# A decoder's attention stage with its softmax sum by a second matmul, halves divided apart, and ScalarE and VectorE in another order

## The chip, the cores and the metric

The kernel runs on one core of a Trainium2 chip. The time is the device time of one launch in microseconds. Before the change three runs took 1655.58, 1657.11 and 1658.94 us; the median is 1657.11 us. Engines are TensorE (PE; its weight loads PEld), VectorE (DVE), ScalarE (ACT), GpSimd (POOL) and SyncE (SP), which issues DMAs.

## The reference, cut to what matters

A layer has three parts, each added to its input: attention, a recurrence with cross attention, and a routed feed-forward. The change is in the first.

```python
def _L0_attn_ref(x, Wq, Wk, Wv):          # x: layernorm of (128, 64, 128)
    q = (x @ Wq.T).reshape(B, S, NH, DK).transpose(0, 2, 1, 3)   # 16 heads of 8
    k = x @ Wk.T                           # one head of keys, 8 wide
    v = x @ Wv.T                           # one head of values, 8 wide
    dist = jnp.einsum('bhqd,bkd->bhqk', q, k) * scale
    dist = jax.nn.softmax(dist, axis=-1)
    att = jnp.einsum('bhqk,bkd->bhqd', dist, v)
    return att.transpose(0, 2, 1, 3).reshape(B, S, DIM_V)
x = x + _L0_attn_ref(_layernorm(x, axis=-1), ...)
x = x + _L0_xattn_ref(_layernorm(x, axis=-1), ctx, ...)   # 64 steps of two LSTM cells
x = x + _L0_ffn_ref(_layernorm(x, axis=-1), ...)          # top 1 of 8 experts
```

## The kernel before

`X` holds all 128 sequences in SBUF as 64 pairs: one pair n is a tile of 128 tokens (two sequences of 64, one on partitions 0 to 63, the other on 64 to 127) by 128 features. The attention stage (lines 364 to 685) handles one pair after another, and each engine runs its own list of steps. A step i works on up to five pairs at once, each in another phase. The helper `run_steps` (line 435) writes steps -3 to 1 out, then a hardware loop with two steps a turn for i from 2 to 59, and then steps 60 to 64. `has(n)` leaves out what lies outside the 64 pairs. Nothing but these lists and the semaphores between them sets the order.

What happens to a pair n, with the names that the trace has:
- VectorE writes `xn`, the normalized tile. TensorE transposes it to `psK`. ScalarE copies that to `xh` as a float16 (L542), and VectorE writes the rest that float16 left out, also to `xh` (L633; called `xl` in the prediction, by its semaphore).
- TensorE multiplies by the query and key weights (`psQ`, `psK`, L452), and by the value weights (`psK`, 8 columns). ScalarE and VectorE split queries and keys again: `hq` and `hk` on ScalarE (L553, L555), `QS` and `KS` on VectorE (L663, L666). Scores go to `psSc` (L459).
- VectorE takes the maximum of each row (`pmx`, `tensor_reduce`, L642) and subtracts it (`pr`, L657). ScalarE takes the exponential in place (L563).
- TensorE transposes `pr` to `psT` (L491), ScalarE copies it to `prT` (two copies, L547). TensorE multiplies with `VB` (L520), which holds per sequence both the values and a block of ones, so that the sum for the softmax comes out of the same matmul. The result takes the first 256 columns of `psT`.
- ScalarE copies these to `pv` (L559), TensorE transposes them back into `psSc` (L486), VectorE takes the reciprocal of the sums (`rden`, L648), multiplies (`yv`, L650), and adds to `X` (L681). In the next step it takes statistics of the new tile with `bn_stats` (L623), for the layernorm of the second part.

In one step VectorE does, in this order: `bn_stats` of pair i-2, `xn` of i+3, `xl` of i+2, the maximum of i+1, reciprocal and `yv` of i-1, `pr` of i+1, `QS` and `KS` of i+2, `VB` of i+1, and `X` of i-1. TensorE begins its step with the transpose of `xn`, which waits for `VB` of the step before. ScalarE does `xh`, two `prT`, `hq`, `hk`, `pv`, and the exponential.

Of the kernel before, what the change touches and what calls it, by code (L numbers as in the profile page):

```python
# [10 lines left out]
ALU = mybir.AluOpType  # L11
ACT = mybir.ActivationFunctionType
AX = mybir.AxisListType

P = 128
# [35 lines left out]
def decoder_kernel(nc, x, ctxT, wqT, wkT, wvT, wi0T, wh0T, bi0, bh0, wi1T, wh1T, bi1, bh1,  # L51
# [4 lines left out]
    with ExitStack() as persist:  # L56
# [307 lines left out]
        with ExitStack() as c2:  # L364
# [12 lines left out]
            s2 = sb("s2", [P, 8])  # L377
            pmv = sb("pmv", [P, 2])
            st6 = sb("st6", [P, NPAIR, 6])
            mv = sb("mv", [P, NPAIR, 2])  # L380
# [7 lines left out]
            KS = sb("KS", [P, 2, P], F16)  # L388
            VB = sb("VB", [P, 2, 2, 2, 2, DK])
            pmx = sb("pmx", [P, 2, NH])  # L390
            pr = sb("pr", [P, 2, NH, 64])
            prT = sb("prT", [P, 8, P])
            pv = sb("pv", [P, 2 * P])
            rden = sb("rden", [P, NH])
# [40 lines left out]
            def run_steps(eng, step):  # L435
                for i in range(-3, 2):
                    step(i, i % 2)
                with nc.Fori(2, NPAIR - 5, 2, engines=[eng.engine], hint_back_edge=True) as i:
                    step(i, 0)
                    step(i + 1, 1)  # L440
                for i in range(NPAIR - 4, NPAIR + 1):
                    step(i, i % 2)

            with nc.Block() as block:
                @block.tensor
                def _(pe):
                    pe.wait_ge(v_c, 7)
                    pe.wait_ge(v_w2, QA + 2)
# [17 lines left out]
                    def step(i, u):  # L466
# [11 lines left out]
                        if has(i - 1):  # L478
                            n = i - 1
                            pe.wait_ge(a_o, n + 1)  # L480
                            wait(pe, v_y, n)
                            if has(i) and not has(i + 1):
                                pe.wait_ge(v_sub, i + 1)
                            for k in range(2):
                                c0 = 256 + k * P
                                mm = nc.tensor.transpose(psSc[:, 0, c0:c0 + P], pv[:, k * P:(k + 1) * P], ident[:, :])  # L486
                            mm.then_inc(p_ot, 1)
# [25 lines left out]
                        if has(i):  # L513
                            pe.wait_ge(v_vb, i + 1)
                            for half in range(2):
                                pe.wait_ge(a_pt, 2 * i + half + 1)
                                for b in range(2):
                                    c0 = half * P + 64 * b
                                    for j in range(4):
                                        mm = nc.tensor.matmul(psT[32 * j:32 * j + 32, 0, c0:c0 + 64],  # L520
                                                              VB[:, u, b, :, :, :].rearrange("p s h d -> p (s h d)"),
                                                              prT[:, 4 * half + j, 64 * b:64 * b + 64],
                                                              start=True, stop=True)
                            mm.then_inc(p_o, 1)
# [3 lines left out]
                def _(act):  # L528
                    act.wait_ge(v_st, 2 * NPAIR + 1)
                    nc.scalar.activation(sd[:, :], sd[:, :], ACT.Sqrt).then_inc(a_sd, 1)  # L530
                    act.wait_ge(v_s2, 6)
                    act.wait_ge(v_c, 7)
                    for a in range(QA + 1):
# [3 lines left out]

                    def step(i, u):
                        if has(i + 2):
                            n = i + 2  # L540
                            act.wait_ge(p_xt, n + 1)
                            nc.scalar.activation(xh[:, u, 0, :], psK[:, 0:P], ACT.Copy, scale=S).then_inc(a_xh, 1)  # L542
# [6 lines left out]
                        if has(i + 2):  # L549
# [5 lines left out]
                            nc.scalar.activation(hk[:, :], psK[:, P:2 * P], ACT.Copy, scale=lo[:, 1:2]).then_inc(a_hq, 1)  # L555
                        if has(i):
                            act.wait_ge(p_o, i + 1)
                            wait(act, p_ot, i)
                            nc.scalar.activation(pv[:, :], psT[:, 0, 0:2 * P], ACT.Copy).then_inc(a_o, 1)  # L559
                        if has(i + 1):  # L560
# [6 lines left out]
                def _(dve):  # L567
# [10 lines left out]

                    for u in range(2):
                        for b in range(2):  # L580
                            nc.vector.tensor_copy(VB[:, u, b, 1, :, :],
                                                  pm[:, :].unsqueeze(2).broadcast_to([P, 2, DK])).then_inc(v_c, 1)
                    dve.wait_ge(v_c, 7)

# [10 lines left out]
                    nc.vector.tensor_tensor(lo[:, 1:2], m4[:, 1:2], m4[:, 3:4], ALU.add).then_inc(v_c, 1)  # L595
                    dve.wait_ge(v_c, 9)
                    nc.vector.tensor_scalar(lo[:, :], lo[:, :], DOWN, None, ALU.mult).then_inc(v_s2, 1)
# [22 lines left out]
                    def step(i, u):  # L620
                        if has(i - 2):
                            dve.wait_ge(v_x1, i - 1)
                            nc.vector.bn_stats(x1_stf[:, bass.ds((i - 2) * 6, 6)],  # L623
                                               X[:, bass.ds((i - 2) * D, D)]).then_inc(v_x1st, 1)
                        if has(i + 3):
                            n = i + 3
                            wait(dve, p_xt, n - 1)
                            nc.vector.tensor_scalar(xn[:, 1 - u, :], X[:, bass.ds(n * D, D)], mvf[:, bass.ds(n * 2, 1)],
                                                    rs[:, bass.ds(n, 1)], ALU.subtract, ALU.mult).then_inc(v_xn, 1)
                        if has(i + 2):  # L630
                            n = i + 2
                            dve.wait_ge(a_xh, n + 1)
                            nc.vector.scalar_tensor_tensor(xh[:, u, 1, :], psK[:, 0:P], S, xh[:, u, 0, :],  # L633
                                                           ALU.mult, ALU.subtract).then_inc(v_xl, 1)
                        if has(i + 1):
                            n = i + 1
                            dve.wait_ge(p_s, n + 1)
                            if has(i - 1):
                                dve.wait_ge(p_ot, i)
                            sv = psSc[:, :, 0:256].rearrange("p g (a k) -> p g a k", a=QA)  # L640
                            mxv = pmx[:, 1 - u, :].rearrange("p (g a) -> p g a", g=4)
                            nc.vector.tensor_reduce(mxv, sv, AX.X, ALU.max).then_inc(v_m, 1)  # L642
                        if has(i - 1):
                            n = i - 1
                            dve.wait_ge(p_ot, n + 1)
                            po = psSc[:, 0, 256:512].rearrange("p (k s h d) -> p k s h d", s=2, h=2, d=DK)
                            rd = rden[:, :].rearrange("p (k h) -> p k h", h=2)
                            nc.vector.reciprocal(rd, po[:, :, 1, :, 0]).then_inc(v_rd, 1)  # L648
                            dve.wait_ge(v_rd, n + 1)
                            nc.vector.tensor_tensor(  # L650
                                yv[:, :, :].rearrange("p (k h) d -> p k h d", h=2), po[:, :, 0, :, :],
                                rd.unsqueeze(3).broadcast_to([P, 8, 2, DK]), ALU.mult).then_inc(v_y, 1)
                        if has(i + 1):
# [6 lines left out]
                        if has(i + 2):  # L660
                            n = i + 2
                            dve.wait_ge(a_hq, 2 * n + 1)
                            nc.vector.scalar_tensor_tensor(QS[:, u, :], psQ[:, :], DOWN, hq[:, :],  # L663
                                                           ALU.mult, ALU.subtract)
                            dve.wait_ge(a_hq, 2 * n + 2)
                            nc.vector.scalar_tensor_tensor(KS[:, u, :], psK[:, P:2 * P], DOWN, hk[:, :],  # L666
                                                           ALU.mult, ALU.subtract).then_inc(v_qs, 1)
                        if has(i + 1):
# [3 lines left out]
                            nc.vector.tensor_tensor(  # L672
                                VB[:, 1 - u, :, 0, :, :],
                                psK[:, 256:272].rearrange("p (b d) -> p b d", b=2).unsqueeze(2).broadcast_to([P, 2, 2, DK]),
                                pmv[:, :].unsqueeze(1).unsqueeze(3).broadcast_to([P, 2, 2, DK]),
                                ALU.mult).then_inc(v_vb, 1)
                        if has(i - 1):
                            n = i - 1
                            dve.wait_ge(v_y, n + 1)
                            xrow = X[:, bass.ds(n * D, D)].rearrange("p (a g d) -> p a g d", a=QA, g=4)  # L680
# [1037 lines left out]
```

## Time and profile before

| | before |
|---|---|
| median of 3 runs | 1657.11 us |
| profiled execution | 1655.58 us |
| its span | 1653.8 us |
| mean granted TensorE clock | 0.94 |
| TensorE matmuls busy | 1386.3 us (84%) |
| VectorE busy | 1153.2 us (70%) |
| ScalarE busy | 739.3 us (45%) |

The attention stage begins to work on pairs at about 106 us and ends at about 445 us. Behind it come a short transposing stage, the 64 time steps of the recurrence, and from about 1450 us on the feed-forward. A share of the whole span says little about one stage, so the rows further down are of stretches. In a line of the timeline the first number is the start in us from the start of the span, the second the duration (of several instructions together where `xN` says so), then come engine, line, operation, what is written `<-` what is read, and in brackets the idle time of the engine ahead of it with what ended it. Instructions of one engine can overlap slightly, so the step is best counted from start to start.

### The profile page before, as it was taken

What the parts mean: (1) busy time and instruction counts of PE and PEld (TensorE: products, weight loads), DVE (VectorE), ACT (ScalarE), POOL (GpSimd) and SP (SyncE); (2) the same over time, 40 slices, a digit from 0 to 9 for tenths busy, and PEclk for the clock granted to TensorE, in tenths of its full rate; (3) what the DMA queues carried; (4) which work ended last, traced back from release to release, by engine and by line L of the source; (5) the groups of instructions that cost most, each with busy time, mean ns of one, the idle gap of its engine ahead of it and who ended that gap; (6) DMA issues with size and microseconds to landing.
All of it is one profiled execution on the core that took longest, in us unless ns stands there. A gap on an engine that the chain in (4) does not pass through costs nothing. (4 is left out here: it accounts for less than half of the span.)

```text
span 1653.8 us, 86075 instructions
## 1 busy us (share of the span) xinstructions
PE 1386.3 (84%) x34396; PEld 1208.9 (73%) x34397; DVE 1153.2 (70%) x4637; ACT 739.3 (45%) x2083; POOL 402.2 (24%) x1130
## 2 busy tenths in 40 slices
PE   1627777777558999999999999999999999399997
PEld 1426666666438998888888888888888889266665
DVE  5879999999765676667666776667666766445444
ACT  2427777777423444444444444444444434133332
POOL 0000000000010233333333333333333333223333
PEclk9759999999858999999999999999999999689999
DMA  7000000000243000000000000000000000122221
GB/s 242 1 1 1 0 0 0 0 0 0 63 121 111 12 18 14 14 14 14 14 14 11 14 14 14 14 14 14 14 14 11 14 14 15 47 82 74 74 72 42
DMA packets 42140, 50.64 MB, mean 31 GB/s; under 512 B 5674, under 2 KB 33836, under 8 KB 41800
## 3 DMA queue, kind: packets, MB, share of 16 engines
q1 hardware_dynamic: 35376, 34.98, 7.2%
q0 software_dynamic: 5376, 12.66, 2.2%
q10 hardware_dynamic: 1304, 1.86, 0.3%
q8 instruction: 55, 0.90, 0.2%
q14 instruction: 29, 0.24, 0.1%
HBM read 30.52 MB, written 19.48 MB: 30 GB/s over the span
## 5 line engine op out<-in xcount | busy, mean ns | idle before, releaser
L1053 PE MATMUL sc_ab<-h_a,KH 128*128 128x48 f16 (+2 forms) x4096 | 124.4, 183 | 5.1 <-issue 2.4
L1053 PE MATMUL sc_ab<-h_b,KH 128*128 128x48 f16 (+2 forms) x4096 | 123.0, 183 | 0.0
L1053 PEld LDWEIGHTS sc_ab<-h_a,KH 128*128 128x128 f16 x4096 | 113.5, 96 | 9.6 <-issue 2.5
L980 PE MATMUL z_a<-h_a,WL 128*128 128x64 f16 x2304 | 112.9, 194 | 7.8 <-DVE h_a L1382 1.9
L1103 PEld LDWEIGHTS mx_ab<-pmv_b,VH 128*128 128x128 f16 x4096 | 107.0, 96 | 16.2 <-DVE pmv_b L1433 16.2
L980 PE MATMUL z_b<-h_b,WL 128*128 128x64 f16 x2304 | 112.6, 194 | 6.9 <-DVE h_b L1390 2.8
L1103 PE MATMUL mx_ab<-pmv_b,VH 128*128 128x16 f16 x4096 | 112.9, 169 | 5.2 <-DVE pmv_b L1433 0.4
L1181 POOL MEMSET upper<- 128x128 f16 x1 | 0.2, 205 | 478.3 <-POOLq L66 478.3
L1126 ACT ACTIVATE gt_a<-z_a,sc 128x256 f32<-128x256 f32 x128 | 60.8, 475 | 119.1 <-PE z_a L980 119.1
L1103 PEld LDWEIGHTS mx_ab<-pmv_a,VH 128*128 128x128 f16 x4096 | 112.0, 97 | 2.0 <-DVE pmv_a L1433 1.0
L1103 PE MATMUL mx_ab<-pmv_a,VH 128*128 128x16 f16 x4096 | 112.3, 169 | 1.3 <-issue 0.9
L1053 PEld LDWEIGHTS sc_ab<-h_b,KH 128*128 128x128 f16 x4096 | 113.3, 96 | 0.0
L1126 ACT ACTIVATE gt_b<-z_b,sc 128x256 f32<-128x256 f32 x128 | 60.8, 475 | 116.7 <-PE z_b L980 116.7
L472 PE MATMUL psK<-ident,xn 128*128 128x128 f32 x64 | 20.6, 322 | 109.3 <-DVE VB L672 82.9
L1660 DVE TENSOR_TENSOR hb<-psH,b_sb 128x512 f32<-128x512 f32 x72 | 49.8, 692 | 88.4 <-PE psH L1593 77.6
L1570 POOL DMA_INDIRECT out<-ys,xr x72 | 70.8, 983 | 141.2 <-DVE ys L1672 140.3
L980 PEld LDWEIGHTS z_a<-h_a,WL 128*128 128x128 f16 x2304 | 85.4, 98 | 24.6 <-DVE h_a L1390 11.9
L1607 PEld LDWEIGHTS psY<-X,hT 128*128 128x128 f32 x576 | 76.1, 193 | 34.2 <-issue 34.2
L980 PEld LDWEIGHTS z_b<-h_b,WL 128*128 128x128 f16 x2304 | 85.3, 97 | 20.1 <-DVE h_b L1390 14.1
L547 ACT ACTIVATE prT<-psT 128x512 f32<-128x512 f32 x128 | 70.6, 595 | 59.1 <-PE psT L491 59.1
L472 PEld LDWEIGHTS psK<-ident,xn 128*128 128x128 f32 x64 | 9.0, 140 | 118.7 <-issue 80.2
L1252 POOL DMA_INDIRECT sorted_x<-TOK,slot x64 | 70.3, 1099 | 48.5 <-DVE a_a L1450 23.6
(297 smaller groups left out, 3762.8 us busy)
## 6 DMA issues: line engine op xcount, KB each, us to landing
xr<-sorted_x SPq DMA_DIRECT2D x72, 129.0 KB, 2.1
XT<-in_ctxT SPq DMA_DIRECT2D x1, 4096.0 KB, 13.3
x_scratch<-X SPq DMA_DIRECT2D x1, 4096.0 KB, 16.1
x1r<-x_scratch SPq DMA_DIRECT2D x64, 64.0 KB, 1.8
X<-in_w SPq DMA_DIRECT2D x1, 2048.0 KB, 8.8
b_sb<-in_b SPq DMA_DIRECT2D x1, 2048.0 KB, 21.7
sorted_x<-zt SPq DMA_DIRECT2D x12, 129.0 KB, 9.5
out<-ys,xr POOLq DMA_INDIRECT x72, 2.4
```

The source lines that it names most:

```text
L472: nc.tensor.transpose(psK[:, 0:P], xn[:, u, :], ident[:, :]).then_inc(p_xt, 1)
L547: nc.scalar.activation(prT[:, 4 * k:4 * k + 4, :].rearrange("p n t -> p (n t)"), psT[:, k, :], ACT.Copy).then_inc(a_pt, 1)
L980: mm = nc.tensor.matmul(q.z[layer][:, j * GB:(j + 1) * GB], WL[:, blk + j, w, :], mov[m], start=False, stop=False, skip_group_check=True)
L1053: mm = nc.tensor.matmul(A.S[:, WIDE * n:WIDE * n + streamed(n)], KH[:, k, pair * P:(pair + 1) * P], A.h[1][:, 2 * n:2 * n + streamed(n) // ...
L1103: mm = nc.tensor.matmul(A.M[:, WIDE * n:WIDE * (n + 1)], VH[:, k, pair, :], A.pm[:, 2 * n:2 * n + WIDE // 2, :].rearrange("p b k -> p (b k)"),
L1126: nc.scalar.activation(L.gt[l][:, :, :].rearrange("p g b -> p (g b)"), L.z[l][:, 0:4 * GB], ACT.Tanh, scale=sc[:, I0 + l:I0 + l + 1]).then ...
L1181: pool.memset(upper[:, :], 1.0).then_inc(g_c, 1)
L1252: pool.indirect_dma_start(xs_dram, bass.IndirectOffsetOnAxis(slot[:, u:u + 1], 0), TOK[:, u, :], None).then_inc(d_sc[u], 16)
L1570: pool.indirect_dma_start(out_rows, bass.IndirectOffsetOnAxis(xr[:, u, AT_ROW:].bitcast(U32), 0), ys[:, u % 4, :], None, bounds_check=last ...
L1607: mm = nc.tensor.matmul(psY[:, u, 0:P], hT[:, u, c, :], w2_sb[:, bass.ds(col + c * P, P)], start=(c == 0), stop=(c == FC - 1))
L1660: nc.vector.tensor_tensor(hb[:, u, :], psH[:, u, :], b1_sb[:, bass.ds(col, FF)], ALU.add).then_inc(v_hb, 1)
```

## The change

- `VB` loses its block of ones. The ones lie in a tile `ob` of their own, written once. For each of the two halves of `prT` TensorE now does four matmuls with `VB` and four with `ob`, each over all 128 columns; before there were four for each of the two sequences, over 64 columns. Both sequences' values are in the weights, so the result has twice the width (512 columns of `psT`), of which the crossed halves are not used.
- The `pv` copy has 512 columns, and there are four transposes back. VectorE takes reciprocal and `yv` for each sequence in an instruction of its own, on 64 partitions.
- ScalarE copies `pv` at the start of the next step, ahead of `xh`. VectorE begins a step with `xl`, then `xn` (which now has the wait for `v_x1` too), then `bn_stats`. `KS` comes ahead of `QS`, with one wait for both.
- The hardware loop is made without the hint for its back edge.

```diff
@@ run_steps
-                with nc.Fori(2, NPAIR - 5, 2, engines=[eng.engine], hint_back_edge=True) as i:
+                with eng.Fori(2, NPAIR - 5, 2) as i:
@@ tensor
-                            wait(pe, v_y, n)
+                            wait(pe, v_y, 2 * n)
...
-                            for k in range(2):
-                                c0 = 256 + k * P
-                                mm = nc.tensor.transpose(psSc[:, 0, c0:c0 + P], pv[:, k * P:(k + 1) * P], ident[:, :])
+                            for k in range(4):
+                                c0 = 256 + k % 2 * P
+                                mm = nc.tensor.transpose(psSc[:, k // 2, c0:c0 + P], pv[:, k * P:(k + 1) * P], ident[:, :])
...
-                                for b in range(2):
-                                    c0 = half * P + 64 * b
+                                for w, c0 in ((VB[:, u, :, :, :], 0), (ob[:, :, :, :], 256)):
                                     for j in range(4):
-                                        mm = nc.tensor.matmul(psT[32 * j:32 * j + 32, 0, c0:c0 + 64],
-                                                              VB[:, u, b, :, :, :].rearrange("p s h d -> p (s h d)"),
-                                                              prT[:, 4 * half + j, 64 * b:64 * b + 64],
+                                        mm = nc.tensor.matmul(psT[32 * j:32 * j + 32, 0, c0 + half * P:c0 + (half + 1) * P],
+                                                              w.rearrange("p a b d -> p (a b d)"), prT[:, 4 * half + j, :],
                                                               start=True, stop=True)
@@ scalar
                     def step(i, u):
+                        if has(i - 1):
+                            n = i - 1
+                            act.wait_ge(p_o, n + 1)
+                            wait(act, p_ot, n)
+                            nc.scalar.activation(pv[:, :], psT[:, 0, :], ACT.Copy).then_inc(a_o, 1)
...
-                        if has(i):
-                            act.wait_ge(p_o, i + 1)
-                            wait(act, p_ot, i)
-                            nc.scalar.activation(pv[:, :], psT[:, 0, 0:2 * P], ACT.Copy).then_inc(a_o, 1)
@@ vector
-                    for u in range(2):
-                        for b in range(2):
-                            nc.vector.tensor_copy(VB[:, u, b, 1, :, :],
-                                                  pm[:, :].unsqueeze(2).broadcast_to([P, 2, DK])).then_inc(v_c, 1)
+                    for b in range(2):
+                        nc.vector.tensor_copy(ob[:, b, :, :], pm[:, :].unsqueeze(2).broadcast_to([P, 2, DK])).then_inc(v_c, 1)
...
-                            nc.vector.reciprocal(rd, po[:, :, 1, :, 0]).then_inc(v_rd, 1)
-                            dve.wait_ge(v_rd, n + 1)
...
+                            for b in range(2):
+                                q = slice(64 * b, 64 * b + 64)
+                                nc.vector.reciprocal(
+                                    rden[q, :].rearrange("p (k h) -> p k h", h=2),
+                                    psSc[q, 1, 256:512].rearrange("p (k b h d) -> p k b h d", b=2, h=2, d=DK)[:, :, b, :, 0]
+                                ).then_inc(v_rd, 1)
+                            dve.wait_ge(v_rd, 2 * n + 2)
+                            for b in range(2):
...
+                                    ALU.mult).then_inc(v_y, 1)
```

On VectorE, the second step of a turn of the loop stood so before, from the update of `X` that ends the first step (`L48`, `ISA` and `REGISTER_ALU` are register work of the sequencer, `xh` here is `xl`):

```order
L681 TENSOR_TENSOR X<-X,yv 128x128
L623 ISA
L623 BN_STATS x_st<-X 128x6
L628 ISA x2
L628 TENSOR_SCALAR xn<-X,mv,rs 128x128
L633 SCALAR_TENSOR_TENSOR xh<-psK,xh 128x128
L639 REGISTER_ALU
L642 TENSOR_REDUCE pmx<-psSc 128x16
L648 RECIPROCAL rden<-psSc 128x16
L650 TENSOR_TENSOR yv<-psSc,rden 128x128
L48 REGISTER_ALU
L657 TENSOR_TENSOR pr<-psSc,pmx 128x1024
```

And so it stands with the change, at the same place:

```order
L687 TENSOR_TENSOR X<-X,yv 128x128
L621 REGISTER_ALU
L622 SCALAR_TENSOR_TENSOR xh<-psK,xh 128x128
L628 ISA x2
L628 TENSOR_SCALAR xn<-X,mv,rs 128x128
L633 ISA
L633 BN_STATS x_st<-X 128x6
L639 REGISTER_ALU
L642 TENSOR_REDUCE pmx<-psSc 128x16
L648 RECIPROCAL rden<-psSc 64x16 x2
L652 REGISTER_ALU
L655 TENSOR_TENSOR yv<-psSc,rden 64x128 x2
```

`xl` has moved from third place to directly behind `X`, and reciprocal and `yv` are two each, on 64 partitions.

On ScalarE the second step of a turn stood so before, from the exponential of the first step (`pr<-pr`):

```order
L563 ACTIVATE pr<-pr,s 128x1024
L541 REGISTER_ALU
L542 ACTIVATE xh<-psK 128x128
L546 ISA
L547 ACTIVATE prT<-psT 128x512
L546 REGISTER_ALU
L547 ACTIVATE prT<-psT 128x512
L553 ACTIVATE hq<-psQ,lo 128x512
L555 ACTIVATE hk<-psK,lo 128x128
L559 ACTIVATE pv<-psT 128x256
```

With the change:

```order
L563 ACTIVATE pr<-pr,s 128x1024
L540 REGISTER_ALU
L542 ACTIVATE pv<-psT 128x512
L545 REGISTER_ALU
L546 ACTIVATE xh<-psK 128x128
L550 ISA
L551 ACTIVATE prT<-psT 128x512
L550 REGISTER_ALU
L551 ACTIVATE prT<-psT 128x512
L557 ACTIVATE hq<-psQ,lo 128x512
```

The `pv` copy now stands between the exponential and `xh`, and is twice as wide.

## Rows read from the trace of the kernel before

**Rows 1.** Busy time of each engine by stretch, for the steady part of the attention stage.

```profile
core 0: us, PE busy (x) PEld busy (x) DVE busy (x) ACT busy (x) POOL busy (x), PEclk, DMA share, GB/s
126.00:436.00 310.00, 227.51 (x6229) 199.46 (x6230) 284.38 (x668) 225.91 (x426) 0.00 (x0) 0.96 0.00 0
```

**Rows 2.** Waits from 130 to 430 us: total us, times, longest us.

```profile
PE psK L472 <- DVE VB L672: 79.1, 59, 1.6
...
DVE x_st L623 <- DVE X L681: 7.3, 28, 0.3
```

**Rows 3.** Timeline, VectorE's instructions of one step and the next reduces.

```profile
150.73 1.21 DVE L657 TENSOR_TENSOR pr<-psSc,pmx 128x1024 f32<-128x1024 f32 x1
...
151.86 0.68 DVE L663 SCALAR_TENSOR_TENSOR QS<-psQ,hq 128x512 f16<-128x512 f32 x1
...
152.46 0.28 DVE L666 SCALAR_TENSOR_TENSOR KS<-psK,hk 128x128 f16<-128x128 f32 x1
152.66 0.18 DVE L672 TENSOR_TENSOR VB<-psK,pmv 128x32 f32<-128x32 f32 x1
152.76 0.28 DVE L681 TENSOR_TENSOR X<-X,yv 128x128 f32 x1
...
153.18 0.29 DVE L623 BATCH_NORM_STATS2 x_st<-X  x1
...
153.46 0.35 DVE L628 TENSOR_SCALAR xn<-X,mv,rs 128x128 f32 x1
...
153.72 0.28 DVE L633 SCALAR_TENSOR_TENSOR xh<-psK,xh 128x128 f16<-128x128 f32 x1
...
153.95 1.23 DVE L642 TENSOR_REDUCE pmx<-psSc 128x16 f32<-128x1024 f32 x1
...
155.09 0.25 DVE L648 RECIPROCAL rden<-psSc 128x16 f32<-128x16 f32 x1
...
155.37 0.29 DVE L650 TENSOR_TENSOR yv<-psSc,rden 128x128 f32<-128x128 f32 x1
...
155.58 1.21 DVE L657 TENSOR_TENSOR pr<-psSc,pmx 128x1024 f32<-128x1024 f32 x1
...
163.80 1.23 DVE L642 TENSOR_REDUCE pmx<-psSc 128x16 f32<-128x1024 f32 x1
```

**Rows 4.** Timeline, ScalarE and TensorE in the same step.

```profile
149.31 1.08 ACT L547 ACTIVATE prT<-psT 128x512 f32<-128x512 f32 x2 [0.79 <-PE psT L491]
...
150.77 0.65 PE L520 MATMUL psT<-prT,VB 128*32 128x64 f32 x32
...
151.25 0.36 ACT L555 ACTIVATE hk<-psK,lo 128x128 f16<-128x128 f32 x1
...
151.98 1.15 ACT L563 ACTIVATE pr<-pr,s 128x1024 f32<-128x1024 f32 x1
...
152.98 0.30 PE L472 MATMUL psK<-ident,xn 128*128 128x128 f32 x1 [1.55 <-DVE VB L672]
...
153.32 0.28 ACT L542 ACTIVATE xh<-psK 128x128 f16<-128x128 f32 x1 [0.19 <-PE psK L472]
...
153.47 0.44 PE L486 MATMUL psSc<-ident,pv 128*128 128x128 f32 x2
```

**Rows 5.** Timeline, the first exponential and the copy behind it.

```profile
116.83 1.15 ACT L563 ACTIVATE pr<-pr,s 128x1024 f32<-128x1024 f32 x1
117.88 0.26 ACT L542 ACTIVATE xh<-psK 128x128 f16<-128x128 f32 x1
```

**Rows 6.** Timeline of the recurrence, reciprocals on 128 and on 64 partitions.

```profile
701.57 0.16 DVE L1362 RECIPROCAL TOK<-smt 128x1 f32<-128x1 f32 x1
...
703.79 0.15 DVE L1416 RECIPROCAL r_a<-sum_a 64x1 f32<-64x1 f32 x1
```

**Rows 7.** Timeline of the feed-forward loop, weight loads in mid turn and at the back edge.

```profile
1529.35 0.14 PEld L1584 LDWEIGHTS psX<-ident,xr 128*128 128x128 f32 x1 [0.28 <-issue]
...
1532.61 0.14 PEld L1584 LDWEIGHTS psX<-ident,xr 128*128 128x128 f32 x1 [0.91 <-issue]
```

More of the change, by code:

```diff
@@ L378, in decoder_kernel @@
             pmv = sb("pmv", [P, 2])
+            ob = sb("ob", [P, 2, 2, DK])
             st6 = sb("st6", [P, NPAIR, 6])
@@ L388, in decoder_kernel @@
             KS = sb("KS", [P, 2, P], F16)
-            VB = sb("VB", [P, 2, 2, 2, 2, DK])
+            VB = sb("VB", [P, 2, 2, 2, DK])
             pmx = sb("pmx", [P, 2, NH])
@@ L392, in decoder_kernel @@
             prT = sb("prT", [P, 8, P])
-            pv = sb("pv", [P, 2 * P])
+            pv = sb("pv", [P, 512])
             rden = sb("rden", [P, NH])
@@ L446, in _ @@
                 def _(pe):
-                    pe.wait_ge(v_c, 7)
+                    pe.wait_ge(v_c, 5)
                     pe.wait_ge(v_w2, QA + 2)
@@ L531, in _ @@
                     act.wait_ge(v_s2, 6)
-                    act.wait_ge(v_c, 7)
+                    act.wait_ge(v_c, 5)
                     for a in range(QA + 1):
@@ L577, in _ @@
                                             AX.XY, ALU.add).then_inc(v_c, 1)
-                    for u in range(2):
-                        for b in range(2):
-                            nc.vector.tensor_copy(VB[:, u, b, 1, :, :],
-                                                  pm[:, :].unsqueeze(2).broadcast_to([P, 2, DK])).then_inc(v_c, 1)
-                    dve.wait_ge(v_c, 7)
+                    for b in range(2):
+                        nc.vector.tensor_copy(ob[:, b, :, :], pm[:, :].unsqueeze(2).broadcast_to([P, 2, DK])).then_inc(v_c, 1)
+                    dve.wait_ge(v_c, 5)
                     nc.vector.tensor_scalar(s2[:, 5:8], pw[:, 5:8], 2.0 ** -13, None, ALU.mult).then_inc(v_s2, 1)
@@ L595, in _ @@
                     nc.vector.tensor_tensor(lo[:, 1:2], m4[:, 1:2], m4[:, 3:4], ALU.add).then_inc(v_c, 1)
-                    dve.wait_ge(v_c, 9)
+                    dve.wait_ge(v_c, 7)
                     nc.vector.tensor_scalar(lo[:, :], lo[:, :], DOWN, None, ALU.mult).then_inc(v_s2, 1)
@@ L620, in step @@
                     def step(i, u):
[L621 to L629, printed above, removed]
                         if has(i + 2):
@@ L634, in step @@
                                                            ALU.mult, ALU.subtract).then_inc(v_xl, 1)
+                        if has(i + 3):
+                            n = i + 3
+                            wait(dve, p_xt, n - 1)
+                            wait(dve, v_x1, i - 1)
+                            nc.vector.tensor_scalar(xn[:, 1 - u, :], X[:, bass.ds(n * D, D)], mvf[:, bass.ds(n * 2, 1)],
+                                                    rs[:, bass.ds(n, 1)], ALU.subtract, ALU.mult).then_inc(v_xn, 1)
+                        if has(i - 2):
+                            if not has(i + 3):
+                                dve.wait_ge(v_x1, i - 1)
+                            nc.vector.bn_stats(x1_stf[:, bass.ds((i - 2) * 6, 6)],
+                                               X[:, bass.ds((i - 2) * D, D)]).then_inc(v_x1st, 1)
                         if has(i + 1):
@@ L645, in step @@
                             dve.wait_ge(p_ot, n + 1)
-                            po = psSc[:, 0, 256:512].rearrange("p (k s h d) -> p k s h d", s=2, h=2, d=DK)
-                            rd = rden[:, :].rearrange("p (k h) -> p k h", h=2)
-                            nc.vector.reciprocal(rd, po[:, :, 1, :, 0]).then_inc(v_rd, 1)
-                            dve.wait_ge(v_rd, n + 1)
-                            nc.vector.tensor_tensor(
-                                yv[:, :, :].rearrange("p (k h) d -> p k h d", h=2), po[:, :, 0, :, :],
-                                rd.unsqueeze(3).broadcast_to([P, 8, 2, DK]), ALU.mult).then_inc(v_y, 1)
+                            for b in range(2):
[6 more added lines that the diff above has]
+                            for b in range(2):
+                                q = slice(64 * b, 64 * b + 64)
+                                nc.vector.tensor_tensor(
+                                    yv[q, :, :].rearrange("p (k h) d -> p k h d", h=2),
+                                    psSc[q, 0, 256:512].rearrange("p (k b h d) -> p k b h d", b=2, h=2, d=DK)[:, :, b, :, :],
+                                    rden[q, :].rearrange("p (k h) -> p k h", h=2).unsqueeze(3).broadcast_to([64, 8, 2, DK]),
+                                    ALU.mult).then_inc(v_y, 1)
                         if has(i + 1):
@@ L661, in step @@
                             n = i + 2
-                            dve.wait_ge(a_hq, 2 * n + 1)
-                            nc.vector.scalar_tensor_tensor(QS[:, u, :], psQ[:, :], DOWN, hq[:, :],
-                                                           ALU.mult, ALU.subtract)
                             dve.wait_ge(a_hq, 2 * n + 2)
                             nc.vector.scalar_tensor_tensor(KS[:, u, :], psK[:, P:2 * P], DOWN, hk[:, :],
+                                                           ALU.mult, ALU.subtract)
+                            nc.vector.scalar_tensor_tensor(QS[:, u, :], psQ[:, :], DOWN, hq[:, :],
                                                            ALU.mult, ALU.subtract).then_inc(v_qs, 1)
@@ L672, in step @@
                             nc.vector.tensor_tensor(
-                                VB[:, 1 - u, :, 0, :, :],
+                                VB[:, 1 - u, :, :, :],
                                 psK[:, 256:272].rearrange("p (b d) -> p b d", b=2).unsqueeze(2).broadcast_to([P, 2, 2, DK]),
@@ L678, in step @@
                             n = i - 1
-                            dve.wait_ge(v_y, n + 1)
+                            dve.wait_ge(v_y, 2 * n + 2)
                             xrow = X[:, bass.ds(n * D, D)].rearrange("p (a g d) -> p a g d", a=QA, g=4)
```

## The prediction

> **What bounds the kernel now.** I read the table of busy time by stretch first. In the attention stage [rows 1] 310 us hold 284.4 us of VectorE work (92%), 227.5 us of TensorE and 225.9 us of ScalarE, at a granted clock of 0.96. The list of waits for nearly the same stretch comes next: TensorE waits 79.1 us for VectorE's `VB`, in 59 of the some 61 steps, while VectorE's largest wait is one for itself, 7.3 us in 28 times, where `bn_stats` waits for the update of `X` [rows 2]. So VectorE sets the pace and the others wait for it.
>
> The timeline gives the step. Two `tensor_reduce` that stand two steps apart start at 153.95 and 163.80 us, which is 4.93 us a step [rows 3]. Between the starts of VectorE's instructions I count: reduce to reciprocal 1.14 (153.95 to 155.09), reciprocal to `yv` 0.28, `yv` to `pr` 0.21, `pr` to `QS` 1.13, `QS` to `KS` 0.60, `KS` to `VB` 0.20, `VB` to `X` 0.10, `X` to `bn_stats` 0.42, then `xn` 0.28, `xl` (the second write of `xh`) 0.26, and reduce 0.23. That is 4.85, one of the two kinds of step; the pair makes 9.85. Only 0.14 us of it is idle: from the end of `X` (152.76 + 0.28) to `bn_stats` at 153.18. Everything that ScalarE and TensorE do for the next `xl` is hidden behind `X`, `bn_stats` and `xn`: the transpose and the `xh` copy run from 152.98 to 153.60, and `xl` starts at 153.72 [rows 3, 4].
>
> **The order of the step, counted from the start of `pr`.** This is the main term. The change puts `xl` directly behind `X`, with `xn` and `bn_stats` after it, and on ScalarE it puts the `pv` copy between the exponential and the `xh` copy. So all that stands between `pr` and `xl` is now one chain across two engines:
> - `pr` to the exponential: 1.25 (150.73 to 151.98) [rows 3, 4];
> - exponential to the next ScalarE instruction: 1.05. Where nothing else was awaited, the copy behind the exponential started at 117.88, after a start at 116.83 [rows 5];
> - the `pv` copy is now 128x512 from PSUM to f32, the form of the `prT` copies. Two of them take 1.08 us [rows 4]; one alone takes 0.60 (1.08 less the 0.48 between their starts), so 0.48 to the next start;
> - the `xh` copy 0.28 [rows 4], and a hand-over of 0.04, as from the end of `pr` (150.73 + 1.21) to the exponential.
>
> Together 3.10. `X` still starts at 2.03 (152.76 less 150.73): `KS` and `QS` change places and together take the same time, so I cost that at nothing. It waits for both copies now; `hk` ends at 151.61, 0.25 us before VectorE is free for it [rows 3, 4], and that cover grows when the step does. `X` ends at 2.31, and VectorE is idle for 0.79 us until `xl`. The other road to `xl`, through the transpose, is ready earlier: `VB` at 1.93, transpose 0.32 behind it (152.98), 0.34 more until `xh` (153.32), 0.28 and 0.04, which is 2.91.
>
> Then `xn`, `bn_stats` and the reduce. Their three spacings in the old order were 0.28, 0.26 and 0.23; I keep their sum, 0.77, so the reduce starts at 3.87. The wait of `xn` for `v_x1` is met long before. The reduce also waits for the transposes of `pv`. `pv` ends at 1.25 + 1.05 + 0.60 = 2.90; two transposes took 0.44 [rows 4], one more takes at most another 0.15, so four end by 2.90 + 0.04 + 0.74 = 3.68, still ahead of 3.87. If the clock is low there this cover is gone, and it costs a few tenths in such a step.
>
> **The halves.** The reciprocal and `yv` become two instructions each, on partitions 0 to 63 and 64 to 127, with the same elements on each partition. Half the partitions don't halve the time: a reciprocal on 64 partitions took 0.15 us where one on 128 took 0.16 [rows 6]. So this adds one reciprocal and one `yv` to each step. The bounds are how they overlap. Neighbours on the same partitions start 0.08 before the end of the one ahead (`KS`, 0.28 long, to `VB` in 0.20). The reciprocal and `yv`, where the second waits for the first, stand 0.03 apart. No row shows neighbours on different partitions. I take the dearer end for the first half to the second and for `yv` to `pr`, since that pair has the operands in question: 0.28 (second reciprocal) + 0.28 (`yv`) + 0.32 (second `yv`) + 0.32 (`pr`) = 1.20. The cheap end is 0.17 + 0.28 + 0.21 + 0.21 = 0.87.
>
> The Trainium skill (VectorE: DVE Perf Modes, section on two Vector instructions with no wait between them) says that an instruction whose input or output starts in another quarter of the partitions than the last one's is held until all earlier ones have finished. By that rule the dearer end is right; by the overlap of `KS` and `VB` alone it would be the cheap one, 0.33 us a step less. No row of the kernel before can show it.
>
> **The sum.** Step after: 3.10 + 0.77 + 1.14 + 1.20 = 6.21 us, against 4.93, so 1.28 more. Steps with all parts in them are those with i from 1 to 60, 60 of them: 76.8 us.
>
> **TensorE.** It has 0.65 us for the product with `VB` now [rows 4]. The 32 matmuls become 32 with 128 columns each instead of 64, so between nothing and another 0.65; `pv` needs 0.15 to 0.30 more for its two extra transposes. At the end of a step TensorE waits for `VB` some 1.3 us (79.1 in 59 times) [rows 2], and the step gets 1.28 us longer, so at full clock both are hidden; if they weren't, at most 0.95 us would appear in a step. At the lower of its two levels (1.2 against 2.4 GHz) they are not hidden in full. A mean granted clock of 0.96 over 310 us [rows 1] is 25 us at half clock; a stage a quarter longer has 6 us more of that, in which TensorE does 3 us less work. I add 2. The dropped waits of `bn_stats` (7.3 us) are already in the new sum. Two fewer copies ahead of the stage are worth under 0.5 us.
>
> **The loop.** The back edge loses its hint, 28 times on each of three engines. The last stage has such a loop: TensorE's weight load was idle 0.91 us at the back edge and 0.28 in other turns, so 0.63 [rows 7]. Here TensorE waits for `VB` at that point, VectorE is idle 0.79 us between `X` and `xl`, and ScalarE's queue has an exponential of 1.15 us running. I take nothing. The other end is that ScalarE only turns back when the exponential is over: 0.63 to 0.91 us in 28 turns, 18 to 25 us.
>
> The Trainium skill (Runtime: NRT & Kernel Launch, section on instruction fetch mechanics) says that a taken branch costs a fetch if its target is outside the pages held. VectorE's loop has some fifty instructions, so by this rule it would cost nothing; rows 7 show that TensorE's does cost something in a longer loop.
>
> The profiled execution took 1655.58 us, 1.8 more than its span of 1653.8; the median is 1657.11. 1655.6 + 76.8 + 2 = 1734.4, say 1735. Against the median the same sum would be 1.5 higher.
>
> **The rivals.**
> 1. The halves overlap. Step 5.88, 0.95 more, 57 + 2 us: 1715. For it: neighbours overlap everywhere in the step. Against: none of them change partitions. 0.20.
> 2. The unhinted back edge shows, on ScalarE or VectorE, once every two steps, 18 to 25 us on top: 1753 to 1760. For it: 0.63 us stood open on TensorE [rows 7]. Against: the instruction ahead of the branch runs 1.15 us on ScalarE. 0.18.
> 3. Only the added VectorE work counts, the chain over ScalarE being shorter than I read: 4.93 + 0.28 + 0.32 + 0.11 less the 0.2 of stall saved is 5.44, 31 us more: 1687. It needs `xl` ready at 2.3 instead of 3.10, and even the transpose's road gives 2.91. 0.04.
> 4. Faster. `bn_stats` leaves the place where it waited for `X`, and the chain hides. If the halves cost nothing and the copy to `xh` came before `X` ended, the step would lose the idle 0.14 to 0.26 us, some 0.2 in 60 steps: 1644. The point from which it decides is exponential plus `pv` below 0.8 us; rows 4 and 5 give 1.5. 0.02, and 0.01 that all evens out.
>
> **How the numbers follow.** My forecast has 0.55. The range leaves out cases 3 and 4 and the ends of the others: 1706 to 1762, which takes in 1715, 1735 and 1760. Under 0.2% (3.3 us) this kernel can't be told from no change. Faster 0.02, same 0.01, slower 0.97.
>
> **What would show it.** Reduces 6.2 us apart; `xl` preceded by 0.8 us of idle released by the `xh` copy of ScalarE; `pv` starting 1.05 after the exponential; two reciprocals 0.28 apart and two `yv` 0.32 apart (0.17 and 0.21 for rival 1); no alternation between odd and even steps beyond 0.2 us (0.6 or more for rival 2). It is wrong in its main term if `xl` is not preceded by idle time, or if TensorE no longer waits for `VB`.

## The result and the profile after

The changed kernel takes 1736.36 us (median of 4 runs, 1734.19 to 1737.6) against 1656.34 us for the kernel before (4 runs). The ratio is 1.0481, 95% interval 1.0462 to 1.0501. The forecast was 1735, with a range from 1706 to 1762. The profiled execution took 1734.93 us, its span is 1733.2 us and its mean granted clock 0.929 (0.94 before).

The table of busy time for the same stretch as [rows 1]: VectorE, 284.4 us of 310 before, now does 258.2, TensorE slightly more than before, ScalarE less, and the granted clock is 0.90 instead of 0.96.

```profile
core 0: us, PE busy (x) PEld busy (x) DVE busy (x) ACT busy (x) POOL busy (x), PEclk, DMA share, GB/s
126.00:436.00 310.00, 233.36 (x5055) 202.21 (x5053) 258.20 (x630) 187.67 (x340) 0.00 (x0) 0.90 0.00 0
```

The list of waits, 130 to 490 us (engine, tile and line, what it waited for, total us, times, longest), answers to [rows 2]:

```profile
PE psK L473 <- DVE VB L678: 83.3, 57, 1.9
...
ACT pr L563 <- DVE pr L664: 43.0, 42, 1.2
DVE xh L622 <- ACT xh L546: 41.7, 57, 0.8
...
DVE KS L670 <- ACT hk L559: 5.1, 14, 0.5
```

VectorE's wait for its own update of `X` is gone. In its place it waits for ScalarE's `xh` in every step, 0.73 us on average, and in some steps for `hk`, since `KS` now comes first. Nobody else stopped waiting for VectorE: TensorE's wait for `VB` is as long as it was.

One step in the timeline, VectorE and ScalarE, from one reduce to the next, as [rows 3, 4] had it:

```profile
163.99 1.21 DVE L642 TENSOR_REDUCE pmx<-psSc 128x16 f32<-128x1024 f32 x1
...
165.12 0.53 DVE L648 RECIPROCAL rden<-psSc 64x16 f32<-64x16 f32 x2
...
165.68 0.61 DVE L655 TENSOR_TENSOR yv<-psSc,rden 64x128 f32<-64x128 f32 x2
...
166.32 1.22 DVE L664 TENSOR_TENSOR pr<-psSc,pmx 128x1024 f32<-128x1024 f32 x1
...
167.58 1.15 ACT L563 ACTIVATE pr<-pr,s 128x1024 f32<-128x1024 f32 x1 [1.18 <-DVE pr L664]
...
168.36 0.28 DVE L687 TENSOR_TENSOR X<-X,yv 128x128 f32 x1
...
168.63 0.58 ACT L542 ACTIVATE pv<-psT 128x512 f32<-128x512 f32 x1
...
169.11 0.27 ACT L546 ACTIVATE xh<-psK 128x128 f16<-128x128 f32 x1
...
169.41 0.29 DVE L622 SCALAR_TENSOR_TENSOR xh<-psK,xh 128x128 f16<-128x128 f32 x1 [0.78 <-ACT xh L546]
...
169.84 0.34 DVE L628 TENSOR_SCALAR xn<-X,mv,rs 128x128 f32 x1
170.10 0.28 DVE L633 BATCH_NORM_STATS2 x_st<-X  x1
170.30 1.21 DVE L642 TENSOR_REDUCE pmx<-psSc 128x16 f32<-128x1024 f32 x1
```

From the start of `pr` (166.32) `xl` comes at 3.09 (forecast 3.10): exponential at 1.26, `pv` 1.05 behind it, `xh` 0.48 behind that, `xl` 0.30 behind that. The two reciprocals together last 0.53: the second starts 0.27 after the first and lasts 0.26. The first `yv` starts 0.56 after the first reciprocal. The two `yv` last 0.61, the second starting some 0.31 after the first, and `pr` starts 0.64 after the first of them. The step is 6.31 us.

All 64 reduces of the stage give the step in each kernel. In the next table "clean" is the mean of the two kinds of step that repeat at full clock, "mean" is from the first reduce to the last over 63. Each ratio is to runs of the kernel before that were taken beside that kernel, so it can differ slightly from the quotient of the times shown.

| kernel | clean step, us | mean step, us | time, us | ratio to before, 95% interval |
|---|---|---|---|---|
| before | 4.93 | 5.11 | 1656.3 | |
| after | 6.26 | 6.38 | 1736.4 | 1.0481, 1.0462 to 1.0501 |
| order_only | 5.34 | 5.72 | 1693.4 | 1.0218, 1.0195 to 1.0240 |
| vector_order | 5.32 | 5.77 | 1696.3 | 1.0233, 1.0211 to 1.0256 |
| scalar_order | 4.93 | 5.14 | 1657.3 | 0.9997, 0.9985 to 1.0009 |
| halves_only | 5.66 | 5.84 | 1704.6 | 1.0277, 1.0256 to 1.0298 |
| twice_full | 5.24 | 5.54 | 1683.3 | 1.0149, 1.0129 to 1.0169 |
| layout_only | 5.79 | 6.07 | 1725.4 | 1.0414, 1.0388 to 1.0440 |
| swapped | 6.14 | 6.24 | 1730.6 | 1.0444, 1.0427 to 1.0462 |
| hint_only | 4.93 | 5.15 | 1652.9 | 0.9963, 0.9947 to 0.9979 |
| after_hint | 6.26 | 6.35 | 1740.3 | 1.0503, 1.0481 to 1.0525 |
| filled | 4.93 | 5.03 | 1652.3 | 0.9971, 0.9960 to 0.9982 |
| early_vb | 4.56 | 4.61 | 1622.7 | 0.9790, 0.9764 to 0.9816 |
| early_vb_nohint | 4.56 | 4.61 | 1617.4 | 0.9769, 0.9749 to 0.9788 |

Where the 79.4 us between the two spans lie: 79.7 from the first reduce to the last (322.1 to 401.8 us), 2.8 at the two ends of the stage, -4.2 in the pass of `bn_aggr` right behind it, and 1.1 in the rest.

### The profile page after: what moved, and what is told of

Same layout as the page of the kernel before. It is cut to its first block and busy times, and to the rows that moved or that the text cites. A ratio compares the mean times of both kernels' runs of the same rounds, so it can differ in the third digit from the quotient of the medians.

```text
span 1733.2 us, 86487 instructions
## 1 busy us (share of the span) xinstructions
PE 1453.0 (84%) x34524; PEld 1264.6 (73%) x34525; DVE 1191.0 (69%) x4763; ACT 749.5 (43%) x2083; POOL 401.6 (23%) x1130
## 5 line engine op out<-in xcount | busy, mean ns | idle before, releaser
L563 ACT ACTIVATE pr<-pr,s 128x1024 f32<-128x1024 f32 x64 | 73.4, 1148 | 48.0 <-DVE pr L664 47.8
```

What stands on the lines that cost most here:

```text
L563: nc.scalar.activation(pn, pn, ACT.Exp, scale=s2[:, 3:4]).then_inc(a_ex, 1)
```

## The experiments

**Order alone.** `order_only` has both new orders and `pv` at its old width; `vector_order` and `scalar_order` have one each. The edit on VectorE (the other, on ScalarE, is the one in the change, with 256 columns):

```diff
-   bn_stats(i-2)   waits for v_x1
-   xn(i+3)
-   xl(i+2)
+   xl(i+2)
+   xn(i+3)         waits for v_x1
+   bn_stats(i-2)
```

> The kernel before with the new order alone: on ScalarE pv (still 256 wide) ahead of xh, on VectorE xl, xn, bn_stats and KS before QS; layout, halves and hint as before. Theory: xl becomes ready 2.9 us after the start of pr and nothing covers it, so the reduce starts at 3.75 instead of 3.30: 0.45 us a step, 27 us, about 1683 us. Rival, the order costs nothing and all of the loss is VectorE's added instructions: 1656 us.

> The kernel before with only VectorE's order changed (xl, xn, bn_stats; KS before QS). Theory: the road over TensorE's transpose makes xl ready at 2.91, xn and bn_stats no longer fill that gap: 0.45 us a step, 27 us, about 1683, the same as both orders together. Rival, it needs both orders: 1656.

> The kernel before with only ScalarE's pv copy (256 wide) moved ahead of xh. Theory: xl is ready 2.89 us after pr starts and is wanted at 2.99, so hardly anything, 1656 to 1661. Rival, ScalarE's chain alone makes the loss: 1680 or more.

VectorE's order makes the whole loss and ScalarE's none: 1.0233, 1.0218 with both, and 0.9997. In the clean steps of `order_only` `xl` starts 2.90 or 2.87 us behind `pr` (2.90 or 2.84 in `vector_order`), after 0.56 to 0.59 us of idle time, where 2.9 was expected. The next lines are of a step at low clock. There `xl` waits 0.54 us for `xh`, which came behind the transpose (164.48 to 164.81); and ahead of that `KS` waits 0.69 us for `hk`:

```profile
163.44 0.29 DVE L666 SCALAR_TENSOR_TENSOR KS<-psK,hk 128x128 f16<-128x128 f32 x1 [0.69 <-ACT hk L560]
...
164.34 0.28 DVE L683 TENSOR_TENSOR X<-X,yv 128x128 f32 x1
...
164.84 0.28 ACT L547 ACTIVATE xh<-psK 128x128 f16<-128x128 f32 x1
...
165.16 0.29 DVE L625 SCALAR_TENSOR_TENSOR xh<-psK,xh 128x128 f16<-128x128 f32 x1 [0.54 <-ACT xh L547]
```

The clean step, 5.34, is 0.41 more than before, close to the 0.45 expected. The time is 36 us more where 27 were expected. The rest lies in steps at low clock: mean less clean step was 0.18 before and is 0.38 here, 12 us more over the stage. Not all of that need be the clock itself. `KS` now stands first and has the wait for both copies. From 130 to 390 us VectorE waits there so:

```profile
DVE KS L666 <- ACT hk L560: 15.1, 16, 1.1
```

Before, it waited 4.8 us in 6 times in that stretch, for `hq` at `QS`. In the step shown `hk` ended 0.25 us behind `hq`, so by my estimate from that step the swap costs up to 4 us in these 16. It was costed at nothing in the prediction. No run changes this place alone, so the share of it stays open; in a clean step it costs nothing, as `X` starts at 2.02 behind `pr` in both orders.

**The halves.** `halves_only` splits reciprocal and `yv` by partitions and leaves all else; `twice_full` does each twice on all partitions:

```diff
-nc.vector.reciprocal(rd, po[:, :, 1, :, 0])
+for b in range(2):                       # halves_only
+    nc.vector.reciprocal(rd[64b:64b+64], po[64b:64b+64, :, 1, :, 0])
...
+for r in (rd2, rd):                      # twice_full
+    nc.vector.reciprocal(r, po[:, :, 1, :, 0])
```

> The kernel before, only with reciprocal and yv in two instructions each, on 64 partitions; still one pair of matmuls, 256 columns, the old order and the hint. Theory (an instruction that starts at other partitions waits for the end of the one ahead): spacings 0.28, 0.28, 0.32, 0.32 in place of 0.28 and 0.21, 0.71 us a step, 43 us, about 1699 us. If neighbours overlap as elsewhere: 0.38 a step, 23 us, 1679. If half the partitions took half the time: under 1670.

> As the kernel with only the halves, but each of the two instructions works on all 128 partitions with the same number of elements on each partition, the first one into a tile that nobody reads: same count of VectorE instructions, same length, no change of partitions. If the change of partitions is what holds instructions apart: 0.17, 0.28, 0.21, 0.21, so 0.38 us more a step, 23 us, about 1679, some 20 us less than the halves. If it is the count of instructions alone: the same as the halves.

Timeline of VectorE, `halves_only` first:

```profile
132.78 0.53 DVE L650 RECIPROCAL rden<-psSc 64x16 f32<-64x16 f32 x2
133.34 0.61 DVE L656 TENSOR_TENSOR yv<-psSc,rden 64x128 f32<-64x128 f32 x2
133.98 1.23 DVE L663 TENSOR_TENSOR pr<-psSc,pmx 128x1024 f32<-128x1024 f32 x1
```

and `twice_full`:

```profile
131.40 0.36 DVE L652 RECIPROCAL rden<-psSc 128x16 f32<-128x16 f32 x2
131.79 0.49 DVE L655 TENSOR_TENSOR yv<-psSc,rden 128x128 f32<-128x128 f32 x2
132.20 1.22 DVE L662 TENSOR_TENSOR pr<-psSc,pmx 128x1024 f32<-128x1024 f32 x1
```

The same count of instructions, with the same work on each partition, lies 0.53 against 0.36 and 0.61 against 0.49 us wide, and `pr` follows at 0.64 against 0.41. The step is 5.66 against 5.24, and 21 us of the time hang on it. So the change of partitions costs more than the added work itself: in the clean step 0.31 for two more instructions, 0.42 for their being held apart. The means differ by less, 5.84 against 5.54, as low clock adds 0.18 a step in the one and 0.30 in the other.

**The halves in another order.** `swapped` is the changed kernel with one word changed:

```diff
-                            for b in range(2):       # the yv halves
+                            for b in (1, 0):
```

> The changed kernel with the two yv halves in the other order: partitions 64 to 127 first, then 0 to 63. The first of them now follows the second reciprocal on the same partitions, and pr, which starts at partition 0, follows a half that starts at 0. Theory (what holds an instruction is a change of the starting partition): pr comes 0.21 instead of 0.32 behind the last half, 0.11 us a step, 6 to 7 us faster than the changed kernel, about 1730. If any instruction on half the partitions holds its neighbour: no change, 1736.

It gave 1730.55 us, 5.8 less than the changed kernel, and a clean step 0.12 shorter. In its timeline `pr` starts 0.54 after the first `yv` (0.64 in the changed kernel):

```profile
176.36 0.61 DVE L655 TENSOR_TENSOR yv<-psSc,rden 64x128 f32<-64x128 f32 x2
176.90 1.21 DVE L664 TENSOR_TENSOR pr<-psSc,pmx 128x1024 f32<-128x1024 f32 x1
```

The last half now begins at partition 0 as `pr` does, and the two overlap. So for this pair it does not matter that it is half the partitions wide; where it begins does. The intervals of the two ratios touch (1.0427 to 1.0462 and 1.0462 to 1.0501), so the time alone would be a weak proof; the spacing in each step is the strong one.

**The layout alone.** `layout_only` is the changed kernel with both old orders and the hint.

> The changed kernel with the old order on ScalarE and VectorE and with the hint: the layout (ones in ob, 128 columns, pv of 512 columns, four transposes, halves) alone. Theory: only VectorE's 0.71 us a step for the halves counts, TensorE's and ScalarE's added work is covered: 43 us, about 1699, the same as the halves alone. Rival, TensorE's wider matmuls or the wide pv copy ahead of the exponential show: 5 to 20 us more than the halves alone.

The rival held, and 21 us more than the halves alone is just above its 5 to 20. In ScalarE's waits from 130 to 390 us `pv` now waits for the wider matmuls (2.1 us in 4 times in `halves_only`). VectorE waits longer for `xh` (0.4 in 2 there), and the reduce for the four transposes (3.9 in 14 there):

```profile
ACT pv L558 <- PE psT L520: 17.0, 42, 0.9
...
DVE xh L630 <- ACT xh L541: 7.0, 13, 0.9
DVE pmx L639 <- PE psSc L487: 6.3, 20, 0.6
```

The clean step is 0.13 longer than with the halves alone, and mean less clean is 0.28 instead of 0.18. That is 14 us of the stage. The other 5 or 6 came in the recurrence, which no edit touches: from the first weight load of its `z_a<-h_a` matmuls to the first `hb` of the last stage this profile has 967.9 us, `halves_only` 962.7, before 960.7, and `filled` 958.1, the ends of what all fourteen profiles have being 958 and 968. What sets this spread is open, so these 5 us are not shown to be the layout's.

**The hint.** `hint_only` takes it from the kernel before, `after_hint` gives it back to the changed kernel:

```diff
-                with nc.Fori(2, NPAIR - 5, 2, engines=[eng.engine], hint_back_edge=True) as i:
+                with eng.Fori(2, NPAIR - 5, 2) as i:
```

> The kernel before, only without the hint for the back edge of the attention loop. If the back edge is covered (TensorE waits for VectorE there, the queues of VectorE and ScalarE hold work of over 1 us): no change, 1654 to 1659 us. If a back edge without a hint stands open on the engine that sets the pace, 28 turns by 0.6 to 0.9 us: 1673 to 1682 us.

> The changed kernel with the hint for the back edge put back. In the kernel before, taking the hint away changed the time by a factor of 0.9963. Theory (the back edge is covered, the step stays as long): within 3 us of the changed kernel, 1733 to 1741 us. Rival, the missing hint costs the changed kernel 18 to 25 us: 1711 to 1718 us.

The steps are not longer without it, 4.93 and 6.26 with and without. But the kernel without it is 0.4% faster, 0.9963 (0.9947 to 0.9979), and in the changed kernel the difference is 3.9 us the same way, though the intervals overlap there. The gain is not in the loop. Behind it come the five steps that are written out, and then the 64 `bn_aggr` of the next stage. In these the timeline of before has a pause of 4.14 us that was ended by nothing the profile shows:

```profile
445.19 3.73 DVE L742 BATCH_NORM_AGGREGATE mvb<-x_st 128x2 f32<-128x6 f32 x55 [0.90 <-PEq L66]
453.06 0.71 DVE L742 BATCH_NORM_AGGREGATE mvb<-x_st 128x2 f32<-128x6 f32 x9 [4.14 <-issue]
```

The changed kernel has none:

```profile
527.72 4.32 DVE L748 BATCH_NORM_AGGREGATE mvb<-x_st 128x2 f32<-128x6 f32 x64 [0.90 <-PEq L66]
```

The ten profiles with the hint (before, `order_only`, `vector_order`, `scalar_order`, `halves_only`, `twice_full`, `layout_only`, `after_hint`, `filled`, `early_vb`) all have this one pause, 4.1 to 4.4 us; the four without (after, `swapped`, `hint_only`, `early_vb_nohint`) have none. So that the hint goes with the pause is shown. The pause lies behind the 53rd to 57th `bn_aggr` in the six kernels with one reciprocal and one `yv` a step, and behind the 37th to 39th in the four with two of each. It comes earlier where more instructions stand ahead of it, so it goes with a place in the list of instructions and not with a time. That it is instructions fetched anew would fit this, but no run shows it.

**The clock.** `filled` is the kernel before with work for TensorE where it waits for `VB`:

```diff
                             mm.then_inc(p_o, 1)
+                            if has(i + 1) and has(i + 2):
+                              for k in range(12):
+                                nc.tensor.matmul(psT[:, 1, 0:P], wst[:, 0, 0, :], xh[:, u, 0, :], start=True, stop=True)
```

> The kernel before with 12 added float16 matmuls of 128 columns into an unused place of psT at the end of each step, where TensorE otherwise waits for VB for over 1 us; nobody reads them. Theory (the stretches of low clock belong to TensorE's idle time in the step, and cost 0.18 us a step on average): no low clock in the steady part, mean step from 5.11 to 4.93, 10 us faster, about 1646. Rival, the clock drops anyway or the filling delays the transpose: 1656 or more.

The table by stretch for 130 to 390 us, at a granted clock of 1.00 where before has 0.96:

```profile
130.00:390.00 260.00, 227.27 (x6008) 198.51 (x6006) 246.08 (x580) 195.82 (x370) 0.00 (x0) 1.00 0.00 0
```

From the fourth step to the 60th there is no step but the two clean kinds, 4.83 and 5.02. The theory on the clock held, but the time came only 4 us down (0.9971), not 10. The stage ends 5.2 us earlier in the profile (440.0 against 445.2); 3.6 us of its gain are lost again in one step behind the loop, where TensorE stood still in the middle of its score matmuls:

```profile
419.05 0.26 PE L459 MATMUL psSc<-KS,QS 32*64 32x64 f16 x15 [3.61 <-issue]
```

This pause too was ended by nothing the profile shows. The profiled span is 1644.2 and the median 1652.33; the ten runs spread from 1645.98 to 1654.52, and the profiled one is the fastest of them. Profile against profile the gain is 9.6 us, by the medians 4, and why is open.

**A faster version.** `early_vb` puts VectorE's order the other way round from the change: work that needs nobody goes where it would wait, and what others wait for goes early.

```diff
-   pr, QS, KS, VB, X | bn_stats, xn, xl, reduce
+   pr, KS, VB, QS, X | xn, bn_stats, xl, reduce
@@ tensor, ahead of the transpose of xn
-                            wait(pe, v_qs, n)
+                            wait(pe, v_ks, n)
```

> An attempt to beat both: the kernel before with VectorE in the order pr, KS, VB, QS, X, xn, bn_stats, xl, reduce, and the transpose of xn waiting for KS and VB only. xn fills the time in which bn_stats waited for X, and the transpose starts under QS. Theory (VectorE's idle time is 0.14 to 0.26 us a step and can be filled): reduce at 3.08 instead of 3.30 after pr, 0.22 us a step, 13 us faster, about 1643. Rival, ScalarE's or TensorE's chain takes over: 1650 to 1657.

> The version with VB and the transpose early, now also without the hint. The hint's absence gave a factor of 0.9963 on the kernel before, and the steps did not get shorter there. If that gain is real wherever it lies: about 1617 us. If the attention loop runs at 4.56 us a step with nothing idle on VectorE, the back edge may stand open: up to 28 turns by 0.3 us more, 1631. Forecast 1620.

0.9790, two and a half times the gain that was expected, and 0.9769 without the hint. VectorE has no wait left in the list from 130 to 390 us, its busy time is 258.05 of 260, and the clock is 1.00:

```profile
130.00:390.00 260.00, 205.08 (x5817) 175.96 (x5815) 258.05 (x629) 203.29 (x400) 0.00 (x0) 1.00 0.00 0
```

The step fell from 4.93 to 4.56 (0.22 expected, 0.37 found, since `xn`, `bn_stats` and `xl` now follow each other at 0.20 to 0.34 with no wait among them), and the 0.18 of low clock fell to 0.05. The first is 22 us over the stage; the second is 8 us more that I had not counted. Without the hint the step is the same, and the pause of 4.1 us behind the loop is gone.

## Why the prediction was right, and where it was not

- **What bounds it, and the chain between `pr` and `xl`.** Right, with 3.10 forecast and 3.09 read. `vector_order` and `scalar_order` show the road: at the old width of `pv` ScalarE's part comes at most 0.03 us later than the transpose does, and VectorE's order makes the idle time. The wide `pv` lengthens it from 2.9 to 3.1.
- **The halves.** The dearer end was the right one: 0.28, 0.28, 0.32, 0.32 forecast, 0.27, 0.30, 0.31, 0.33 read. The Trainium skill's rule (VectorE: DVE Perf Modes, on two Vector instructions with no wait between them) agrees with this case: `halves_only` against `twice_full` is its test, with 0.53 to 0.36 us, and `swapped` confirms that the starting partition is what counts. Rival 1, overlap, is out.
- **`xn`, `bn_stats` and the reduce.** Forecast 0.77 together, read 0.89 (169.41 to 170.30) in one kind of step and 0.79 in the other (150.25 to 151.04). `xn` starts 0.43 or 0.32 after `xl`, as the register work for its operands stands behind `xl`: in the trace four short sequencer instructions fill 169.43 to 169.84, and three in the other kind of step. This term was 0.02 or 0.12 too small, so the clean step is 6.26 instead of 6.21.
- **TensorE and the clock.** This step missed in its sign. I scaled the time at low clock with the stage and added 2 us. In fact there was far more of it, 0.90 instead of 0.96, but a step lost less to it, 0.12 against 0.18 us: the term was about -4. That the longer step covers it is my reading; no run tests it. The wider matmuls and transposes are covered in a clean step of the changed kernel, as forecast; at low clock the cover is gone in some steps, as the prediction warned: the reduce waits for the transposes 2.2 us in 13 times from 130 to 490 us, in steps that take 6.57 instead of 6.31. With the old order the same work costs 14 us in the stage (`layout_only`), so the cover seems to come from the idle time of VectorE. The parts don't add up: 70 us for the layout and 36 for the order would be 106, and the change costs 80.
- **`KS` ahead of `QS`.** Costed at nothing. That holds in a clean step. At low clock `KS` waits for `hk`, in the changed kernel 5.1 us in 14 times; that was left out of the sum.
- **The loop.** Right that the back edge is covered: both steps of a turn differ by 0.10 us, and `pv` stands 1.05 behind the exponential in each. Rival 2 is out. I did not see that the hint costs something behind the loop, 4.2 us that the change wins back.
- **The other rivals.** Rival 3 and the faster one needed `xl` by 2.3; it came at 3.09.

Against the 79.4 us between the spans, the sum of 78.8 had two terms too high, the clock by 6 us and the pause by 4, and others too low: 0.05 us a step (3 us), 60 steps counted where 63 distances grew (4 us), the ends of the stage (3) and the rest (1). The agreement to 1 us is luck; that of the step to 0.05 is not.

## What to carry to other kernels

When one engine sets the pace, write its list so that whatever others wait for comes early and whatever waits for nobody stands just ahead of each of its waits; here the same work took 5.3 us a step in one order and 4.56 in another. Count an instruction split over partitions as two in full, and as two that don't overlap with their neighbours: begin a half where the last instruction began. When the busy engine idles, look at what TensorE's clock does as well: the order that gained 22 us by its shorter step gained 8 more by less low clock.

## What was not expected of the hardware

- A hint on a loop's back edge went with a pause of 4.1 to 4.4 us on VectorE, 24 to 31 us behind the last turn of the loop, in all of ten profiles, and in none of four without it.
- The granted clock in 130 to 390 us fell from 0.96 to between 0.87 (`vector_order`) and 0.91 (`layout_only`) when a step grew by 0.3 us or more, and rose to 1.00 when TensorE's idle time was filled or the step shortened.
